# Bias tables of a neighbourhood-attention block: built on the chip, or laid out ahead and loaded by one copy each

**Profiler page.** How to read it: one execution, slowest core, us unless ns; L and a number is a source line. 1 busy time by engine, 2 the same in 40 slices (tenths; PEclk the granted TensorE clock), 3 DMA queues, 4 the chain that set the end, 5 groups by cost and what they waited for, 6 DMA issues and landing times.

```text
span 317.1 us, 6341 instructions
## 1 busy us (share of the span) xinstructions
PE 227.3 (72%) x2472; PEld 159.5 (50%) x2472; DVE 206.1 (65%) x440; ACT 96.6 (30%) x173; POOL 63.5 (20%) x73
## 2 busy tenths in 40 slices
PE   0057797746416253668898989878999977698995
PEld 0053333635306253444566667555757654475665
DVE  4975359950008079955788888869797989784301
ACT  1021455312020000332542425241525232534750
POOL 9993000201073000598000000000000000021100
PEclk9997569767555555569999999999999999956999
DMA  8620034555589942322121202020111112000011
GB/s 219 118 13 0 0 94 90 102 114 100 110 134 124 80 65 31 55 41 54 28 54 28 52 22 58 13 57 11 41 37 36 40 33 46 4 3 3 0 50 50
DMA packets 34263, 17.50 MB, mean 55 GB/s; under 512 B 22128, under 2 KB 33824, under 8 KB 34240
## 3 DMA queue, kind: packets, MB, share of 16 engines
q1 hardware_dynamic: 28112, 13.90, 21.7%
q0 software_dynamic: 4736, 2.50, 7.0%
q10 hardware_dynamic: 1392, 0.79, 0.9%
HBM read 3.16 MB, written 0.84 MB: 13 GB/s over the span
## 4 chain that ended last, share of the span: by engine, by line
PE 36%; DVE 27%; SPq 16%; DMA 11%; issue 6%; ACT 3%; DVEq 0%; ACTq 0%
SPq L331 11%; PE bank L663 5%; DMA vT<-vK 4%; DVE nm L965 4%; PE bank L687 4%; PE bank L709 4%; PE bank L727 4%; PE bank L787 3%; PE bank L689 3%; SPq L337 3%; DVE den L987 3%; DVE xn L929 2%; DMA vK<-vT 2%; PE bank L777 2%; PE bank L730 2%
## 5 line engine op out<-in xcount | busy, mean ns | idle before, releaser
L965 DVE TENSOR_REDUCE nm<-bank 128x2 f32<-128x352 f32 x96 | 46.3, 518 | 11.9 <-PE bank L689 10.7
L505 ACT ACTIVATE prob<-prob 128x512 f32<-128x512 f32 x48 | 29.8, 629 | 45.6 <-DVE prob L955 45.4
L689 PE MATMUL bank<-km,qc 128*128 128x352 f32 x96 | 40.1, 444 | 0.0
L955 DVE TENSOR_TENSOR prob<-bank,biask 128x512 f32<-128x512 f32 x48 | 32.2, 685 | 6.7 <-PE bank L709 6.2
L687 PE MATMUL bank<-biasq,identb 128*128 128x352 bf16 x96 | 30.9, 322 | 5.7 <-DVE nm L965 3.1
L908 DVE TENSOR_TENSOR csum<-vT 96x512 f32<-96x512 f32 x8 | 8.4, 1055 | 37.3 <-DMA vT<-vK 37.3
L663 PE MATMUL bank<-xi,wqk_sb 128*96 128x256 f32 x96 | 28.4, 426 | 4.9 <-DVE kc L977 3.5
L626 PE MATMUL bank<-vK,toep 128*128 128x128 f32 x96 | 19.4, 374 | 16.4 <-DMA vK<-vT 11.6
L709 PE MATMUL bank<-qm,kc 128*128 128x320 f32 (+1 forms) x144 | 26.9, 306 | 2.4 <-DMA qm<-nmT 2.0
L638 PE MATMUL bank<-wo_sb,uT 96*128 96x96 f32 x64 | 14.2, 424 | 19.4 <-DVE uT L911 19.4
L626 PEld LDWEIGHTS bank<-vK,toep 128*128 128x128 f32 x96 | 17.2, 273 | 19.1 <-DMA vK<-vT 13.4
(11 more groups left out here) (105 smaller groups left out, 389.9 us busy)
## 6 DMA issues: line engine op xcount, KB each, us to landing
vK<-vT SPq DMA_DIRECT2D x24, 128.0 KB
qm<-qc SPq DMA_DIRECT2D x32, 72.0 KB
vT<-vK SPq DMA_DIRECT2D x16, 128.0 KB
km<-kc SPq DMA_DIRECT2D x32, 48.0 KB
vT<-vK POOLq DMA_DIRECT2D x8, 128.0 KB, 5.8
x_sb<-in_x SPq DMA_DIRECT2D x4, 192.0 KB, 4.8
km<-kc SPq DMA_DIRECT2D x32, 24.0 KB
out<-x SPq DMA_DIRECT2D x4, 192.0 KB, 2.1
```

The costliest lines, as they stand in the source:

```text
L505: act.activation(prob[u % 3][:, :, :], prob[u % 3][:, :, :], ACT.Exp).then_inc(p_done, 1)
L689: pe.matmul(ps, qc[1 - p][:, g, f * P:(f + 1) * P], km[1 - p][:, g, n:n + 2, k0:k0 + QB_KEYS], start=False, stop=True).then_inc(max_ready, 1)
L955: nc.vector.tensor_tensor(prob[u % 3][:, :, :], p_s[u % 2][:, :].rearrange("p (i q) -> p i q", i=HG), biask[:, HG * g:HG * g + HG, f * P:( ...
L965: nc.vector.tensor_reduce(nm[:, n:n + 2, f], p_max[m % 2][:, 0:2 * QB_KEYS].rearrange("p (n k) -> p n k", n=2), AX_X, ALU.max).then_inc(ma ...
```

**Timings so far.**

| | before |
|---|---|
| median of three runs | 316.4 us (315.78 to 320.97) |
| span of the profiled execution | 317.1 us |
| TensorE busy (share of the span) | 227.3 us (72%) |
| VectorE | 206.1 us (65%) |
| ScalarE | 96.6 us (30%) |
| GpSimd | 63.5 us (20%) |
| DMA packets, bytes | 34263, 17.50 MB |
| of them on GpSimd's (software) queue | 4736, 2.50 MB, 7.0% of 16 engines' span |
| biasq<-rowq | 16 copies of 42 KB, 9.9 us to landing |
| vT<-vK on GpSimd's queue | 8 copies of 128 KB, 5.8 us to landing |

**Reference program.**

```python
x = mixer(x)        # RMS norm, u and v projections with silu, convolution of v along both axes, u * out, Wo, + x
# attention on layer_norm(x), 12 heads of 8 channels, window k = 7
sh = clip(arange(H) - k // 2, 0, H - k)            # first key row of each query row; sw likewise
bh = sh[:, None] + arange(k) - arange(H)[:, None] + (k - 1)
bias = rpb[:, bh][:, :, :, bw]                     # rpb: (12, 13, 13) -> one value per head, query, window key
scores = einsum(q, k_nb) + bias
out = einsum(softmax(scores), v_nb) @ w_proj + b_proj
x = x + out
x = x + gelu(layer_norm(x) @ w1 + b1) @ w2 + b2
```

**Patch.** kernel() lays both tables out in full as float32 arrays and hands them over in place of rpb and its reversed copy. biasq and biask are each loaded by one copy: bias_max (128 x 4224, converted to bf16 on the way) on GpSimd's queue behind the attention weights, at the start; bias_score (128 x 3072) on the sync engine's queue behind the returns. The fills, the helper tiles, the 32 loads and the 56 copies go away, with their waits.

```diff
@@ sync engine
-            sp.wait_ge(s_fillq, 1)
-            for i in range(W):
-                sp.dma_start(rowq[i:i + 1, :, :, win(i):win(i) + KS],
-                             rpb[:, :, win(i) - i + KS - 1:win(i) - i + 2 * KS - 1].unsqueeze(0)).then_inc(s_rowq, 16)
-
...
-            sp.wait_ge(s_fill, 3)
-            sp.wait_ge(s_rowk, 16 * W)
-            key_bias(sp, BK_RUNS, s_bk)
+            sp.dma_start(biask[:, :, :], bias_score).then_inc(s_bk, 16)
@@ gpsimd
-            nc.gpsimd.memset(rowq[:, :, :, :], NEG).then_inc(s_fillq, 1)
-            nc.gpsimd.memset(rowk[:, :, :, :], NEG).then_inc(s_fill, 1)
-            nc.gpsimd.memset(biasq[:, :, :, :], NEG).then_inc(s_fill, 1)
-            nc.gpsimd.memset(biask[:, :, :], NEG).then_inc(s_fill, 1)
-
             pool.dma_start(wqk_sb[:, :, :], wqk).then_inc(s_attw, 16)
...
-            pool.wait_ge(s_fill, 3)
-            for i in range(W):
-                ws = [q for q in range(W) if win(q) <= i < win(q) + KS]
-                pool.dma_start(rowk[i:i + 1, :, :, ws[0]:ws[-1] + 1],
-                               rpb_rev[:, :, ws[0] - i + KS - 1:ws[-1] - i + KS].unsqueeze(0)).then_inc(s_rowk, 16)
-
+            pool.dma_start(biasq[:, :, :, :], bias_max).then_inc(s_bq, 16)
...
-            pool.wait_ge(s_rowq, 16 * W)
-            for q in range(H):
-                blk, p0 = q // 8, (q % 8) * W
-                r = (win(q) - QB_BASE[blk]) * W
-                d = win(q) - q + KS - 1
-                pool.dma_start(biasq[p0:p0 + W, :, blk, r:r + KS * W].rearrange("p n (a b) -> p n a b", b=W),
-                               rowq[:, :, d:d + KS, :]).then_inc(s_bq, 16)
-
...
-                pool.wait_ge(s_bk, 16 * N_BK)
                 nc.gpsimd.memset(vaug[0][:, :, :, :], 0.0).then_inc(s_init, 1)
@@ tensor
-            pe.wait_ge(s_bq, 16 * H)
+            pe.wait_ge(s_bq, 16)
@@ vector
-                    dve.wait_ge(s_bk, 16 * N_BK)
+                    dve.wait_ge(s_bk, 16)
@@ host
+def _bias_tables(rpb):
+
+    qy, qx, ky, kx = np.ogrid[0:H, 0:W, 0:H, 0:W]
+    lo = np.array([win(i) for i in range(H)])
+    seen = (lo[qy] <= ky) & (ky < lo[qy] + KS) & (lo[qx] <= kx) & (kx < lo[qx] + KS)
+    dy, dx = np.where(seen, ky - qy, 0) + KS - 1, np.where(seen, kx - qx, 0) + KS - 1
+    full = np.where(seen, rpb[:, dy, dx], np.float32(NEG))
+    by_query = np.stack([full[:, f * HALF:(f + 1) * HALF, :, QB_BASE[f]:QB_BASE[f] + QB_ROWS] for f in range(2)], 1)
+    by_query = by_query.reshape(HEADS, 2, P, QB_KEYS).transpose(2, 0, 1, 3)
+    by_key = np.concatenate([full[:, h0:h1, :, r0:r0 + P // W].reshape(HEADS, (h1 - h0) * W, P) for r0, h0, h1 in BLOCKS], 1)
+    return by_query, by_key.transpose(2, 0, 1)
```

More of the change, by code:

```diff
@@ L83, with build @@
 ROWS = 3
-def build(nc, x, vecs, rows, consts, wu, wv, wo, lw, ow, ob, wqk, wval, wproj, w1, w2, rpb, rpb_rev, out):
+def build(nc, x, vecs, rows, consts, wu, wv, wo, lw, ow, ob, wqk, wval, wproj, w1, w2, bias_max, bias_score, out):
     ctx = ExitStack()
@@ L144, in build @@
         csum = sb("csum", [C, 2, CN], where=early)
-        rowq = sb("rowq", [W, HEADS, 2 * KS - 1, W], where=early)
-        rowk = sb("rowk", [W, HEADS, 2 * KS - 1, W], where=early)
         early.close()
@@ L168, in build @@
         s_attw = sem("s_attw")
[L169 to L172, removed]
         s_bq = sem("s_bq")
@@ L297, in build @@
         block = ctx.enter_context(nc.Block())
[L299 to L302, removed]
         @block.sync
@@ L1101 @@
         vecs += [columns(a[f"{r}_pw"], RPE), columns(a[f"{r}_pb"], RPE), columns(a[f"{r}_lb"], RPE)]
+    bias_max, bias_score = _bias_tables(a["1_rpb"])
     arrays = {
@@ L1113 @@
         "wproj": head_rows(a["1_w_proj"]), "w1": a["1_w1"], "w2": a["1_w2"],
-        "rpb": a["1_rpb"], "rpb_rev": a["1_rpb"][:, ::-1, ::-1],
+        "bias_max": bias_max, "bias_score": bias_score,
     }
```

**Estimate beforehand.** The prediction took two stretches to decide: the start (VectorE colliding with GpSimd's fills) and the convolution returns (DMA engines full). 316.4 - 4.5 - 9 = 302.9 us; likeliest 303 us, between 296 and 311.

**Outcome.** Change in run time: +3.3%.

The changed kernel takes 326.8 us (median of four runs, 323.12 to 327.83) against 316.1 us before; the ratio is 1.033, 95% interval 1.027 to 1.038. It is slower by 3.3%, although 88 small DMAs and four fills have made way for two loads and GpSimd's busy time falls from 63.5 to 36.4 us.

A forecast was written before the change was run, and what follows sets the result against it.

The forecast's parts named there:

- 4.5 us gained at the start: Inputs of the coefficient network: three VectorE operations, 11.5 us beside GpSimd's fills, should take under 1 us; net gain 4.5 us.
- 9 us at the returns: Convolution results returning from vK to vT: without biasq copies the last lands in 5 or 6 us, not 14.04; gain 9 us.
- The removed waits later on are worth 0.3 us at most: After the start and the returns: dropping the later waits was claimed to gain at most 0.3 us.
- The stretch of 80 to 90 us: During the convolution returns: claimed to show them nearly alone, with DMA engines half busy at 112 GB/s.
- The attention loop and the tail should keep their length: Attention loop and the tail: no change in length claimed.
- The slower case that I named: Start and returns: bias_max load costs 5 us, biask load delays last returns; about 321 us; slower by over 2%: chance 0.04.

**Why the prediction was wrong.**

The forecast was 303 us (296 to 311), from 4.5 us gained at the start and 9 us at the returns of the convolution; measured were 326.8 us, 3.3% more than before. The main cause is a wait that the change removed: GpSimd's wait, between its second and third fill of the attention's tiles, for the biask copies. Taking out that wait alone made the kernel before 4.5% slower (328.8 against 316.0 us).

- **"The removed waits later on are worth 0.3 us at most": this step failed.** I read the wait as its own idle time, 0.31 us. It was the only pause in 18 us of GpSimd work, and VectorE's tensor_scalar that normalises x1 got through in it. Without it that instruction takes 17.9 us instead of 6.0, and the attention's first copy of keys (km) comes 22.9 us after the start of the normalising instead of 11.0: 11.9 us lost. Taking only this wait out of the kernel before gives the same 22.9 us, and putting a wait back there in the changed kernel (for VectorE's normalising) brings it to 312.5 us. The prediction had seen this very collision at the start, where a cast and two tensor_scalars were held beside the fills, and did not look for it elsewhere; the rows of before already show it at 130 us, with a tensor_scalar of 6.0 us among others of 0.33.
- **"4.5 us of gain at the start": wrong in sign.** The collision with the fills was rightly read (the cast went from 4.52 to 0.23 us), though its size was not: the prediction added 4.52 and 7.03 us to 11.5, while the three records overlap and span 7.2 us, of which 6.2 came back (they now end at 5.1 us instead of 11.3). And the price of the 2.2 MB load beside the network's weights was too low. The last weights took 14.2 us to land instead of 6.3, and the coefficient store came 3.1 us later than before, not earlier; VectorE stood idle for 8.5 us ahead of the network's first reciprocal. It waits there for three weights together, though the last to land, ob_sb, is read only at 41.7 us; no run splits that wait. With the load issued behind the addition to x_sb the store comes at 37.5 us instead of 42.3, and the kernel takes 321.1 us. That store is still only 1.7 us sooner than the 39.15 us of before: the weights still took 9.4 us. The attention weights, which used to wait behind the fills, now go out early too; that they take the rest was not tried.
- **"9 us at the returns": right in kind, a little too large.** From the last convolution matmuls to the point where all returns have landed it is 19.0 us instead of 26.7, so 7.7 us. The last return took 10.6 us, not the 5 or 6 us that I assumed; the load of biask in one piece went out 0.8 us behind it, and whether it held the return back is not shown. No run takes out the small bias copies alone, so that the 7.7 us are theirs is read from the traces, not tested. The stretch of 80 to 90 us from which I took the returns' own speed was not theirs alone either: the last copy of the other direction landed at 85.9 us.
- **"The attention loop and the tail should keep their length": it held**, 178.5 and 178.2 us.
- The slower case that I named (loads that hold back the network and the returns, 321 us) was half of it at best: the start did lose 3.1 us, the returns were 7.7 us shorter all the same, and the larger part of the loss lay in neither.

The order of the terms, in us of the two profiled executions: +3.1 (start), +0.6 (up to the last convolution matmuls), -7.7 (returns), +11.9 (GpSimd's unbroken run), -0.3 (the rest), in all 7.6. Had VectorE met its pause as before, the change would have been a gain: it is 1.0% with a wait in place (0.1 to 1.9), and 2.1% with the load moved as well (1.4 to 2.9).

The Trainium skill, page "SBUF — State Buffer", section "Who interferes with whom", says that a VectorE tensor_scalar in a two-port mode and a GpSimd instruction exclude one another, and that the one that issues second fully blocks. The traces here agree that one of the two is held fully (0.32 us became 6.0 and 17.9 us). That the held one issued second they show at the start of the kernel before, where the cast's record begins at 4.15 us, within a fill that runs from 2.85 us; ahead of the attention they don't, as the record of the held tensor_scalar begins at 126.74 us and GpSimd's first copy at 126.81. And the hold is longer than one instruction: the section speaks of blocking for the whole instruction, and here VectorE stayed out over the borders of nine GpSimd instructions that followed each other directly.

**What to carry to other kernels.**

Before a wait is removed, ask what ran in its pause: where GpSimd fills or adds on one side and VectorE has tensor_scalars or casts of its critical path on the other, a pause of 0.3 us may be what lets the critical one in. Put such a wait there on purpose (GpSimd waits for VectorE's result before it goes on with fills that nobody needs yet), rather than leave it to an accident of buffer reuse. And a large load whose data is needed 140 us later should not be issued among the small loads that start the kernel.

**What the runs showed of the hardware.**

- A VectorE tensor_scalar of 128 x 96 float32 that takes 0.32 us alone was held for 17.9 us beside nine GpSimd instructions back to back (two small copies, six fills and a tensor_tensor), in three kernels, and for 6.0 us where GpSimd paused for 0.31 or 0.41 us after the two copies and two fills, in three others. The profile shows the held instruction as busy all that time. At the start of the kernel before, by the rows of its timeline, the cast and the first tensor_scalar did come through between two fills with no pause recorded (they ended at 8.7 us, the next fill had begun at 8.53). What decides between the two cases was not tried, nor whether it is the pause itself or the wait in GpSimd's program that lets VectorE in.
- Other VectorE forms are held too: a scalar_tensor_tensor of 128 x 64 that reads two SBUF tiles took 3.2 us beside GpSimd's 3.4 us tensor_tensor in the changed kernel, and 0.23 us elsewhere.
- The 1.5 MB load of bias_score in one piece, issued right behind the last return, landed in 13.5 us; the 2.2 MB load of bias_max, converted to bf16 on the way, took 12.6 us beside the start's loads and 8.1 us on DMA engines that had nothing else to do.
